# A four-layer graph network on one core: wide VectorE operations with an operand in PSUM, and the last scatters of sending nodes released earlier

### What is the reference?

```
h = relu(layernorm(x));  x = x + norm * (segment_sum((norm*h)[dst], src) + norm*h)
h = relu(layernorm(x));  x = x + sum over k of theta[k] * lap^k(h)
h = relu(layernorm(x));  # relation layer, 86 relations, 16 bases
  msg  = einsum(w_comp[etype], h[src], weight)
  a    = tanh(relu(sum(x_hat * y_hat) / sqrt(32)))
  nei  = segment_sum(a * msg, dst);  cur = h[src[last_e]] @ self_loop_weight
  x = x + relu(where(in_degree > 0, nei + cur, 0))
h = relu(layernorm(x));  x = x + ten steps of 0.9 * norm * segment_sum((norm*h)[src], dst) + 0.1 * h
```

### Which lines change?

Several wide VectorE operations that read two operands from SBUF get one of them through PSUM: the carry of the segment sums (in three pieces), the source norm of the first layer (in two pieces where wide), the row and the digits of the one-hot matrices of the lists, the gate of the relation layer, and its self-loop rows, which ScalarE copies to PSUM in blocks of 40 columns. The 56 scatters no longer wait for the tiles of the third part; numbers 40 to 139 wait only for the list, and 140 to 195 for the third part's rows.

```diff
-SENDS_LISTING, SENDS_FREE, SENDS_BESIDE = 40, 20, 56
+SENDS_LISTING = 40
...
+        NORM = ps[3][:, 2 * EC:3 * EC]
+        SUM_CUT = tuple((k, min(k + 66, EC)) for k in range(0, EC, 66))
+        ADDED = psum[:, 0:70 * D]
+        SPREAD = ps[0][:, 512:1024]
...
-                chain(tt(tmp, bf(CAR), bc(col("head")), ALU.mult))
-                chain(tt(Z, Z, tmp, ALU.add))
+                if tmp is None:
+                    for lo, hi in SUM_CUT:
+                        added = rows(ADDED[:, 0:(hi - lo) * D])
+                        chain(tt(added, bf(CAR, hi - lo), bc(col("head")[:, lo:hi]), ALU.mult))
+                        chain(tt(Z[:, lo:hi, :], Z[:, lo:hi, :], added, ALU.add))
...
-                part, line = c["st1"][:, 0:w], c["st1"][:, XW:XW + w]
+                part = c["st1"][:, 0:w]
+                parts, line = SPREAD[:, 0:w], SPREAD[:, XW:XW + w]
+                digits = SPREAD[:, 2 * XW:2 * XW + 2 * nv * w].rearrange("p (d q) -> p d q", q=w)
...
+                link(V.tensor_copy(parts, part))
...
             def first_layer(lo, hi):
-                xs, z, o, norm = XS[:, lo:hi, :], Z[:, lo:hi, :], OUT[:, lo:hi, :], bc(col("nsrc")[:, lo:hi], D)
-                link(tt(o, M[:, lo:hi, :], norm, ALU.mult))
-                link(tt(z, z, o, ALU.add))
-                link(tt(z, z, norm, ALU.mult))
-                link(tt(xs, xs, z, ALU.add))
-                V.tensor_copy(OWNT[:, lo:hi, 0:D], xs).then_inc(s["l1_own_ready"], 1)
+                for lo, hi in ((lo, (lo + hi) // 2), ((lo + hi) // 2, hi)) if hi - lo > 70 else ((lo, hi),):
+                    xs, z, norm, added = XS[:, lo:hi, :], Z[:, lo:hi, :], bc(NORM[:, lo:hi], D), rows(ADDED[:, 0:(hi - lo) * D])
+                    link(tt(added, M[:, lo:hi, :], norm, ALU.mult))
+                    link(tt(z, z, added, ALU.add))
+                    link(tt(added, z, norm, ALU.mult))
+                    link(tt(xs, xs, added, ALU.add))
+                    last = V.tensor_copy(OWNT[:, lo:hi, 0:D], xs)
+                last.then_inc(s["l1_own_ready"], 1)
...
-            link(tt(M, Z, bc(col("sq_out")), ALU.mult))
-            segment_sums(link, M, s["carry_in"], s["carry_out"], 2, F)
-            dve.wait_ge(s["l2_cs"], EC)
-            link(tt(Z, Z, CUR, ALU.add))
-            link(V.scalar_tensor_tensor(out=XD, in0=Z, scalar=0.0, in1=XD, op0=ALU.max, op1=ALU.add))
+            link(tt(M, Z, bc(MEAN), ALU.mult))
+            segment_sums(link, M, s["carry_in"], s["carry_out"], 2, None)
+            V.memset(small[:, 2:3], 0.0).then_inc(s["tail_ready"], 1)
+            def add_self(lo, hi, h):
+                link(tt(h, Z[:, lo:hi, :], h, ALU.add))
+                return V.scalar_tensor_tensor(out=XD[:, lo:hi, :], in0=h, scalar=0.0, in1=XD[:, lo:hi, :], op0=ALU.max, op1=ALU.add)
+            with_fed(add_self)
...
                 for k in range(lo, hi):
-                    beside = k - SENDS_LISTING - SENDS_FREE
                     if k < SENDS_LISTING:
                         pool.wait_ge(s["dve"], min(marks["ends"] + 5 * (k + 1) // 2, marks["ended"]))
-                    elif 0 <= beside < SENDS_BESIDE:
-                        pool.wait_ge(s["l2_done"], 2 + 4 * L2_TURNS[2][0] + beside)
                     scatter(out, lambda q: OUT[:, q, :], icols["outS"], N - 1, s["outs_scattered"], 1, k)
...
-            S.activation(col("sq_out"), col("score"), ACT.Tanh).then_inc(s["gate_out"], 1)
+            S.activation(MEAN, col("score"), ACT.Tanh).then_inc(s["gate_made"], 1)
+            act.wait_ge(s["l2_cs"], EC)
+            act.wait_ge(s["tail_ready"], 2)
+            feed(XS)
```

More of the change, by code:

```diff
@@ L270, in one_group, with edge_groups @@
             cells = place_eq[:, 0:w * wo].rearrange("p (q c) -> p q c", c=wo)
[L271 to L276, removed]
+            return [(slice(0, w), hot, cells, given)]
+        def edge_groups(hots, cell_parts, givens):
             groups = []
@@ L282, in edge_groups @@
                 groups.append((slice(g * XG, (g + 1) * XG), hot, cells, given))
-            return digits, groups
+            return groups
         def two(tile, first, n, step=None):
@@ L287, in two @@
             return [tile[:, first + k * step:first + k * step + n] for k in range(2)]
-        HOT_N, CELL_N, GIVEN_N, DIGIT_N = XG * P // 2, XG * W // 2, XG * W * 2, 2 * XW
+        HOT_N, CELL_N, GIVEN_N = XG * P // 2, XG * W // 2, XG * W * 2
         place_eq = Tc.rearrange("p c f -> p (c f)").bitcast(f16)
         late = L2_PARTS[-1][0] * D
-        g_at = 2 * HOT_N + 2 * CELL_N + DIGIT_N
-        EDGES = {"l1": edge_groups(two(out_t, 0, HOT_N), two(out_t, 2 * HOT_N, CELL_N), two(out_t, g_at, GIVEN_N),
-                                   out_t[:, 2 * HOT_N + 2 * CELL_N:g_at]),
+        g_at = 2 * HOT_N + 2 * CELL_N
+        EDGES = {"l1": edge_groups(two(out_t, 0, HOT_N), two(out_t, 2 * HOT_N, CELL_N), two(out_t, g_at, GIVEN_N)),
                  "l3": edge_groups(two(pay, x4c_at, HOT_N), two(z_t, late, CELL_N),
-                                   [out_t[:, late:late + GIVEN_N], xs_t[:, late:late + GIVEN_N]],
-                                   pay[:, x4c_at + 2 * HOT_N:x4c_at + 2 * HOT_N + DIGIT_N])}
-        assert g_at + 2 * GIVEN_N <= EW and x4c_at + 2 * HOT_N + DIGIT_N <= EC * OWNW
+                                   [out_t[:, late:late + GIVEN_N], xs_t[:, late:late + GIVEN_N]])}
+        assert g_at + 2 * GIVEN_N <= EW and x4c_at + 2 * HOT_N <= EC * OWNW
         assert late + max(GIVEN_N, 2 * CELL_N) <= EW
@@ L359, in build @@
             u1_ready u1_stored m1_in l1_chain s2_ready s2_stored s_final
-            x2src_in0 x2src_in1 x2src_in2 x2dst_in0 x2dst_in1 x2dst_in2 l2_oh l2_xin l2_xy l2_tr l2_tc l2_mm l2_cs l2_prod l2_done l2_sprod l2_scored gate_in gate_out
+            x2src_in0 x2src_in1 x2src_in2 x2dst_in0 x2dst_in1 x2dst_in2 l2_oh l2_xin l2_xy l2_tr l2_tc l2_mm l2_cs l2_prod l2_done l2_sprod l2_scored tail_ready gate_made
             list_in list_out fits1_set fits_set listed_in listed_out
@@ L970, in segment_sums @@
                 dve.wait_ge(outs, number)
-                chain(tt(tmp, bf(CAR), bc(col("head")), ALU.mult))
-                chain(tt(Z, Z, tmp, ALU.add))
+                if tmp is None:
[3 more added lines that the diff above has]
+                        chain(tt(Z[:, lo:hi, :], Z[:, lo:hi, :], added, ALU.add))
+                else:
+                    chain(tt(tmp, bf(CAR), bc(col("head")), ALU.mult))
+                    chain(tt(Z, Z, tmp, ALU.add))
             listed = [0]
@@ L1075, in spread @@
                 nv = len(values)
-                digits, groups = layout
-                part, line = c["st1"][:, 0:w], c["st1"][:, XW:XW + w]
+                part = c["st1"][:, 0:w]
+                parts, line = SPREAD[:, 0:w], SPREAD[:, XW:XW + w]
+                digits = SPREAD[:, 2 * XW:2 * XW + 2 * nv * w].rearrange("p (d q) -> p d q", q=w)
                 whole = c["tmp2"][:].bitcast(i32)[:, XW:XW + nv * w].rearrange("p (v q) -> p v q", q=w)
@@ L1089, in spread @@
                 link(V.scalar_tensor_tensor(out=line, in0=part, scalar=-float(wo), in1=place, op0=ALU.mult, op1=ALU.add))
-                for g, (cut, hot, cells, given) in enumerate(groups):
+                link(V.tensor_copy(parts, part))
+                for g, (cut, hot, cells, given) in enumerate(layout):
                     n = cut.stop - cut.start
@@ L1093, in spread @@
                         dve.wait_ge(s["place_out"], placed[0] - 1)
-                    link.many([tt(hot, iota_p[:].unsqueeze(1).to_broadcast([P, n, P]), bc(part[:, cut], P), ALU.is_equal),
+                    link.many([tt(hot, iota_p[:].unsqueeze(1).to_broadcast([P, n, P]), bc(parts[:, cut], P), ALU.is_equal),
                                tt(cells, iota_p[:, 1:wo + 1].unsqueeze(1).to_broadcast([P, n, wo]), bc(line[:, cut], wo), ALU.is_equal)])
@@ L1146, in _ @@
             compact_edges(PAY[:, :, D], col("send"), wt, EDGES["l1"])
-            segment_sums(link, PAY[:, :, 0:D], s["carry_in"], s["carry_out"], 1, OUT)
+            segment_sums(link, PAY[:, :, 0:D], s["carry_in"], s["carry_out"], 1, None)
             marks["summed"] = link.n
@@ L1153, in _ @@
             link(V.tensor_copy(OWNT[:, :, D + 3], col("kn")))
+            link(V.tensor_copy(NORM, col("nsrc")))
             def first_layer(lo, hi):
-                xs, z, o, norm = XS[:, lo:hi, :], Z[:, lo:hi, :], OUT[:, lo:hi, :], bc(col("nsrc")[:, lo:hi], D)
-                link(tt(o, M[:, lo:hi, :], norm, ALU.mult))
-                link(tt(z, z, o, ALU.add))
-                link(tt(z, z, norm, ALU.mult))
-                link(tt(xs, xs, z, ALU.add))
-                V.tensor_copy(OWNT[:, lo:hi, 0:D], xs).then_inc(s["l1_own_ready"], 1)
+                for lo, hi in ((lo, (lo + hi) // 2), ((lo + hi) // 2, hi)) if hi - lo > 70 else ((lo, hi),):
[6 more added lines that the diff above has]
+                last.then_inc(s["l1_own_ready"], 1)
```

(23 more changed lines are left out.)

### What does the profiler show before the change?

One profiled execution on the slowest core, in us unless ns is written; L12 is line 12 of the kernel. 1 busy time (PEld: TensorE's weight loads), 2 busy tenths in 40 slices (PEclk: granted clock), 3 DMA queues, 4 the chain that ended last, 5 costly groups with the idle time before them and its releaser, 6 DMA issues.

```text
span 2788.5 us, 14464 instructions
## 1 busy us (share of the span) xinstructions
PE 430.8 (15%) x2105; PEld 213.9 (8%) x2105; DVE 1763.4 (63%) x3102; ACT 330.0 (12%) x1038; POOL 1861.8 (67%) x1786
## 2 busy tenths in 40 slices
PE   0000000000010000000000196392393000006000
PEld 0000000000010000000000032131131000006000
DVE  8998896666679867187865688487889711330000
ACT  0000021111100110011110143241141100000000
POOL 6676677777564672577777456656557777566776
DMA  1001022221100230111201000000000211010000
GB/s 20 15 10 26 15 60 50 50 49 31 27 8 5 63 126 22 33 65 52 64 22 28 7 3 6 10 3 6 6 7 6 109 15 11 5 35 7 11 8 8
DMA packets 68027, 77.00 MB, mean 28 GB/s; under 512 B 34800, under 2 KB 60873, under 8 KB 67193
## 3 DMA queue, kind: packets, MB, share of 16 engines
q0 software_dynamic: 56384, 23.45, 6.4%
q1 hardware_dynamic: 5720, 27.38, 2.5%
q10 hardware_dynamic: 5856, 25.60, 2.4%
HBM read 35.67 MB, written 46.87 MB: 30 GB/s over the span
## 4 chain that ended last, share of the span: by engine, by line
DVE 48%; issue 27%; POOL 9%; PE 8%; another core or an unknown queue 4%; DMA 2%; ACT 1%; DVEq 1%; POOLq 0%; ACTq 0%; SPq 0%
DVE mf L520 7%; POOL out L1552 6%; DVE pay L520 4%; DVE z L520 3%; DVE psum L915 3%; DVE outs L520 3%; DVE psum L523 2%; PE psum L1991 2%; DVE xs L902 2%; DVE mf L902 2%; DVE xs L897 2%; PE psum L1992 2%; DVE st L544 1%; DVE mf L897 1%
## 5 line engine op out<-in xcount | busy, mean ns | idle before, releaser
L1546 POOL DMA_INDIRECT xs<-in_x,i_src x196 | 225.6, 1151 | 126.5 <-issue 53.8
L1552 POOL DMA_INDIRECT out<-outs,i_outS x196 | 233.4, 1191 | 109.6 <-issue 59.7
L1546 POOL DMA_INDIRECT xd<-x_rows,i_dstX x196 | 204.9, 1045 | 113.9 <-DVE z L1362 66.2
L1546 POOL DMA_INDIRECT xd<-in_x,i_dst x196 | 208.3, 1063 | 107.6 <-DVE mf L520 43.6
L1546 POOL DMA_INDIRECT mf<-x_rows,i_srcX x196 | 201.0, 1026 | 97.2 <-issue 64.3
L1552 POOL DMA_INDIRECT out<-outs,i_srcX x196 | 197.8, 1009 | 71.7 <-issue 61.5
L1546 POOL DMA_INDIRECT pay<-payload_by_dst,i_rank x196 | 195.6, 998 | 62.6 <-issue 62.6
L520 DVE TENSOR_TENSOR mf<-mf 128x128 f32<-128x128 f32 (+5 forms) x578 | 175.2, 341 | 11.8 <-DVE mf L520 1.6
L520 DVE TENSOR_TENSOR pay<-psum,pay 128x512 f32<-128x512 f32 x196 | 132.4, 688 | 69.8 <-ACT pay L1871 51.7
L1991 PE MATMUL psum<-pay 64*128 64x512 f16 x196 | 117.7, 600 | 119.3 <-ACT pay L1856 89.8
L1913 PE MATMUL psum<-ident,small 128*128 128x128 f32 x4 | 1.6, 502 | 858.1 <-DVE small L960 858.1
(11 more groups left out here) (461 smaller groups left out, 2488.8 us busy)
## 6 DMA issues: line engine op xcount, KB each, us to landing
z<-in_x ACTq DMA_DIRECT2D x14, 624.0 KB
out<-z ACTq DMA_DIRECT2D x14, 624.0 KB
l_first_rows<-mf SPq DMA_DIRECT2D x2, 3234.0 KB, 9.7
outs<-in_x ACTq DMA_DIRECT2D x6, 624.0 KB
out<-outs ACTq DMA_DIRECT2D x6, 624.0 KB
l_own_rows<-pay SPq DMA_DIRECT2D x1, 3626.0 KB
payload_by_dst<-z SPq DMA_DIRECT2D x1, 3234.0 KB
x_rows<-z SPq DMA_DIRECT2D x1, 3234.0 KB
```

The source lines that it names most:

```text
L1546: G.indirect_dma_start(out=dest(k), out_offset=None, in_=table, in_offset=bass.IndirectOffsetOnAxis(ap=idx[:, k:k + 1], axis=0), bounds_ch ...
L1552: G.indirect_dma_start(out=table, out_offset=bass.IndirectOffsetOnAxis(ap=idx[:, k:k + 1], axis=0), in_=source(k), in_offset=None, bounds_ ...
```

### How fast was the old version?

| | |
|---|---|
| median of 3 runs | 2810.88 us |
| profiled execution, its own time | 2797.15 us |
| its span | 2788.5 us |
| VectorE busy | 1763.4 us, 63% |
| GpSimd busy | 1861.8 us, 67% |
| chain that ended last | VectorE 48%, issue 27%, GpSimd 9%, TensorE 8% |
| storing a table of 3234 KB, issue to landing | 9.7 us |

### What was predicted before the run?

GpSimd was taken to bound the kernel behind the third part's tiles. Gains of 26 and 25 us less 3 made about 48; weighed against 27 if the loop stalls, 42 us of gain: 2769 us, range 2748 to 2796.

### What happened to the run time?

Change in run time: +4.1%.

The changed kernel takes 2929.83 us, the median of 10 runs (2900.74 to 2933.92), against 2811.80 us for the kernel before (10 runs, 2793.51 to 2816.64). The ratio is 1.041, with a 95% interval of 1.038 to 1.045: it is slower by about 118 us. The profiled execution took 2923.59 us.

What follows compares the result with a forecast made beforehand.

Steps and rivals of the forecast that it cites:

- 59 us of slack for VectorE: Before the first gather: next table could be gathered from near 2185 us, but the gather starts at 2244.6 us, behind scatters.
- the 48 us forecast: GpSimd behind the third part's tiles: freer issue and unstretched scatters, less VectorE's extra cost, together shorten the slack about 48 us.
- 26 from free issue: Third part's loop: unpaced at 1.29 us each and some delay, GpSimd issues some 20 more scatters, worth about 26 us.
- 25 from scatters not stretched: Behind the loop: scatters beside VectorE operations on two SBUF operands last 7.30 us instead of 0.98; four cost about 25 us.
- 3 paid back: VectorE gains nothing from reading PSUM and pays about 3 us for pieces and for the feed.
- loses some 30 us and leaves a gain of 27: Third part's first loop pass: VectorE idles between tiles, some 30 us lost; table at about 2217 us, gain about 27 us.
- the 9.21 that the forecast went by: Second part's loop, GpSimd issuing freely: VectorE sat idle for up to 9.21 us between tiles for no releaser shown.
- three passes of 30 us to 2842 us: Tile loop, strongest way to slower: free scatters hold up three passes, 90 us against 59 us of slack; slower's chance 0.05.
- the 25 + 3 − 3 forecast: About 25 us from unstretched scatters, about 3 us net in the first layer, about 3 us paid for pieces and feed.
- where 3 were forecast: First layer: the 5.49 us wait for gathered rows mostly goes, about 3 us net.

### Why was the prediction wrong?

The prediction was 2769 us, 42 us of gain, with a chance of 0.05 for slower. The kernel got 118 us slower. Point by point:

**Main cause.** Indirect DMAs issued back to back on GpSimd hold up TensorE, and the loop of tiles in the relation layer lives on the signals that TensorE gives when a matmul is done. With the 56 waits removed, the scatters run 1.29 us apart without a gap, and a tile of the third part takes some 22.4 us instead of 1.7. In one slow tile the profile, which models the ends of matmuls, has two matmuls done 0.3 us after their start and their signals recorded 13.4 and 20.9 us later; ScalarE, VectorE and the next tile wait for these. With four more matmuls in each tile, whose end nothing waits for, a slow tile took 33.6 us: it is TensorE's instructions that are held up, about 1.4 us each, and not a fixed time for each signal. So the next layer's table is written at 2348.5 us instead of 2174.7, and the first gather from it starts at 2359.7 instead of 2244.6. With only those waits removed from the kernel before, all operands in SBUF, it took 2930.7 us against 2825.0; with the waits put back into the changed kernel it took 2798.0. The waits, and nothing else in the change, cost the time.

**That GpSimd bounds the end, with 59 us of slack for VectorE: right before the change, used up by it.** GpSimd was free for the gathers 51 us earlier, close to the 48 us forecast (26 from free issue, 25 from scatters not stretched, 3 paid back). Both terms came out: the 56 scatters took 74.6 us instead of 101.4, and the last 80, which no longer ran beside the wide operations, 102.6 instead of 129.3. But the table came 174 us later against 59 us of slack: 174 − 59 = 115 us, which is what the first gather lost. The gain on GpSimd became 167 us of idle time.

**That the third part, if it loses such a slow stretch, loses some 30 us and leaves a gain of 27: the step that failed.** The place and the sign were seen. In the kernel before, the second part's loop ran beside gathers 1.30 us apart, VectorE stood idle between tiles, and this was taken for a loss of the loop's first pass, worth about 30 us once. (The longest idle time there was 12.10 us, not the 9.21 that the forecast went by.) In fact that loop recovered when GpSimd made its first pause: gathers 1.30 us apart until 1796.6 us, then gaps of 2.74 and 4.12 us while GpSimd waited for tiles, and tiles about 2 us apart from 1804 on. GpSimd, ScalarE and VectorE in the kernel before:

```profile
1796.55 1.00 POOL L1546 DMA_INDIRECT xd<-x_rows,i_dstX  x1 [0.30 <-issue]
1800.29 1.31 POOL L1546 DMA_INDIRECT xd<-x_rows,i_dstX  x1 [2.74 <-issue]
...
1807.03 1.00 POOL L1546 DMA_INDIRECT xd<-x_rows,i_dstX  x1 [4.12 <-DVE z L1362]
...
1784.30 0.19 ACT L1868 COPY xs<-psum 128x32 f32 x1 [5.96 <-remote]
...
1798.03 0.29 DVE L520 TENSOR_TENSOR pay<-pay 128x128 f32<-128x128 f32 x1 [12.10 <-issue]
```

The hold-up lasts as long as the unbroken row of DMAs does: with a short pause on GpSimd after every fourth scatter in place of the waits, tiles stayed near 2 us and the kernel took 2809.9 us. The change made that row some 180 us long (2013 to 2193), with slow tiles from about 2021 on, and the table came 174 us late: the term of 30 us was too small nearly sixfold. The sentence on how it might get slower, three passes of 30 us to 2842 us, had the right place, but still counted passes.

**What would have given the size.** Two rows of the kernel before: ScalarE's waits for "remote" in the second part's loop grew from 2.94 to 5.96 us in 15 us, on one core, where nothing is remote; and GpSimd's first gaps ended the slow stretch. The paced stretch had 17 scatters in 30 us beside 17 tiles. The waits that looked like a loss of issue time were what kept the loop fast.

**That four wide operations on two SBUF operands stretch scatters, for about 25 us, and operations with one operand in PSUM don't: right.** With the waits put back into the changed kernel, which leaves the PSUM operands as the only change, it is faster by 0.8% (ratio 0.990 to 0.994), 27 us. Scatters of 6.48, 7.30, 6.42 and 9.15 us beside the operations with two SBUF operands became one of 3.58, beside a copy, and the last 80 scatters took 106.4 us instead of 129.3, 23 us less. That the whole gained 27 us, near the 25 + 3 − 3 forecast, isn't followed up by the traces: there the first gather is 11.7 us earlier and the end 0.4 us, beside a kernel before whose profiled execution took 2797.15 us, under its median. In the first layer the wait of 5.49 us is gone, and the operation behind it starts 4.8 us earlier in the changed kernel (928.38 us against 933.16), where 3 were forecast. VectorE's multiply takes 6.69 us either way. The Trainium skill, page "SBUF — State Buffer", section "SBUF: two separate sides", states that an operation of VectorE with two SBUF inputs holds the port pair it shares with GpSimd for the whole instruction, against an operation of GpSimd that reads SBUF; the 7.30 us scatter beside one, against 0.98, agrees (the scatter's rows and row numbers lie in SBUF; which access of its was held, no run shows). The same section says that TensorE never waits on anyone. It says so of the ports; these runs show TensorE's signals late, by a way that they don't show.

**Rivals that don't hold.** The granted clock is given as 1.00 in slow and fast tiles alike, and a matmul of 112 columns is followed by the next after 0.09 us in both. The DMA engines were 5% busy in the slow stretch. Their queues for instructions moved five packets between 2010 and 2210 us, so code loading hardly is it: the Trainium skill, page "Runtime: NRT & Kernel Launch", section "Instruction fetch mechanics", says that a taken branch can force a fetch, but five packets in 200 us don't fit ten slow tiles, most of some 22 us.

**What stays open.** Which shared part TensorE's instructions and GpSimd's DMAs meet at, and whether issuing the DMA or the data behind it does it, wasn't tried. Every execution here, timed or profiled, comes with a recorded span of its instructions, so whether the recording itself has a part in the late signals isn't known. Behind the first gather the traces with PSUM operands take 555 to 561 us to the end, the two without 544 and 546; whether these 10 us or so are a cost of the PSUM operands, larger than the 3 us forecast for pieces and feed, wasn't followed.

### What carries over to other kernels?

Before taking a wait out of a row of GpSimd DMAs, ask what else runs in that stretch: a loop that passes small tiles between TensorE and ScalarE can be slowed more than tenfold by DMAs issued without a gap (here from 1.7 to 22.4 us a tile), and a wait that looks idle may be the gap that keeps it going. If the pacing wait is awkward, a short pause did the same here: about 2 us of work on GpSimd after every fourth scatter held tiles at mostly 1.7 to 2.3 us. On one core, a wait put down to "remote" can be a late signal of a local engine: compare when the signal is recorded with when its matmul began. When a slow stretch shows in a trace, look for what ended it, and ask how long its cause lasts, not how long one example of it was.

### What did the hardware show that was not expected?

- Beside scatters issued 1.29 us apart, TensorE gets through about one instruction for each scatter: a tile of 16 instructions took 22.4 us instead of 1.7, and one with eight more took 33.6 us instead of 2.0. By the profile, which models their ends, the matmuls themselves keep their 0.3 to 0.6 us; the signals behind two of them came 13.4 and 20.9 us late.
- With every fourth interval between scatters 3.66 us long in place of 1.29, nearly all of it was gone.
- The loop stayed fast for a while beside free scatters: in the changed kernel the tiles slowed only from about 2021 us, 8 us after the loop's third part began and 8 us after the last of some scatters that operations of VectorE had stretched to as much as 2.57 us. Which of the two counts isn't shown.
